# Expert stage of a fused audio layer: transposing the activated rows by one transfer per tile

### Which function is being tuned?

```python
def _L0_ffn_ref(hidden_states, ln1_w, ln2_w, Wq, Wk, Wv, Wo, Wr, Wg, Wu, Wd):
    ...
    logits = flat @ Wr
    probs = jax.nn.softmax(logits, axis=-1)
    topv, topi = jax.lax.top_k(probs, K)
    topv = topv / jnp.sum(topv, axis=-1, keepdims=True)
    w = jnp.sum(jax.nn.one_hot(topi, E, dtype=flat.dtype) * topv[..., None], axis=1)
    g = jnp.einsum('td,edf->etf', flat, Wg)
    u = jnp.einsum('td,edf->etf', flat, Wu)
    a = jax.nn.silu(g) * u
    o = jnp.einsum('etf,efd->etd', a, Wd)
    moe_out = jnp.einsum('te,etd->td', w, o).reshape(b, s, d)
    out = jnp.clip(residual + moe_out, -100.0, 100.0)
    return out
```

### What does the change do?

The four transposes on TensorE and the copies out of their PSUM banks go. ScalarE writes the high part of `ga` as float16 into the left half of a buffer `gas` (128 x 1024) in SBUF, VectorE the low part into the right half, and one transposing transfer, issued by ScalarE, writes both transposed into `gaT` (two buffers, by the tile's parity). ScalarE waits for VectorE's low part before it issues the transfer; a small operation, `take_wait`, stands ahead of the issue. The down products take all high x high and high x low pairs first and then the low x high ones, the same 12 matmuls as before. ScalarE's order becomes high part (i), transfer (i), SiLU (i + 1), output (i). The buffers of the late stage start at a multiple of 8 words.

```diff
--- before.py
+++ after.py
@@ -273,13 +273,16 @@
         fkey, fullest, after = (c2((NE,)) for _ in range(3))
         fmax, fe = c2((2,)), c2((2,))
 
-        EARLY_BUFFERS, LATE_BUFFERS = Carve(FREE_B), Carve(FREE_Z)
+        EARLY_BUFFERS, LATE_BUFFERS = Carve(FREE_B), Carve(-(-FREE_Z // 8) * 8)
         xin = [EARLY_BUFFERS((D,)) for _ in range(2)]
         meta = [EARLY_BUFFERS((XW - D,)) for _ in range(6)]
         xTh, xTl = ([EARLY_BUFFERS((DC, 128), f16) for _ in range(2)] for _ in range(2))
         gs = EARLY_BUFFERS((F,))
+        gaT = [LATE_BUFFERS((2 * FC, 128), f16) for _ in range(2)]
+        gaTh, gaTl = ([a[:, FC * n:FC * (n + 1)] for a in gaT] for n in range(2))
         ga = [LATE_BUFFERS((F,)) for _ in range(2)]
-        gaTh, gaTl = LATE_BUFFERS((FC, 128), f16), LATE_BUFFERS((FC, 128), f16)
+        gas = LATE_BUFFERS((2 * F,), f16)
+        gah, gal = gas[:, 0:F], gas[:, F:2 * F]
         yo = [LATE_BUFFERS((D,)) for _ in range(2)]
         zer = LATE_BUFFERS((XW,))
         cnt, ntil, ntil_now, mend, ones8, passed = (LATE_BUFFERS((NE,)) for _ in range(6))
@@ -324,9 +327,9 @@
         b_st_ps b_exp b_pv_ps b_CT b_ct_ps b_cx b_cxT_ps b_cxT b_o_ps
         c_stat c_y b_h2 b_h2_st b_ms2 b_r2 b_h2T_ps b_h2T
         b_lg_ps b_lmx b_lexp b_both b_cnt_ps b_dest b_scat b_h2_free
-        m_dve m_counts m_maps m_zero m_fill m_x0 m_x1 m_xT_ps0 m_xT_ps1 m_xT_high m_xT m_g_ps m_u_ps m_silu m_a m_aT_ps m_aT_high
+        m_dve m_counts m_maps m_zero m_fill m_x0 m_x1 m_xT_ps0 m_xT_ps1 m_xT_high m_xT m_g_ps m_u_ps m_silu m_a m_gah
         m_aT m_y_ps m_y m_meta0 m_meta1 m_meta2 m_meta3 m_gate m_sc0 m_sc1
-        f_dve f_out f_st f_h0 f_h1 f_h2 f_h3 f_h4 f_h5 f_h6 f_h7"""
+        m_gal f_out f_st f_h0 f_h1 f_h2 f_h3 f_h4 f_h5 f_h6 f_h7"""
         s = {n: sem(n) for n in names.split()}
 
         class Chain:
@@ -849,7 +852,7 @@
                 mm(o[:, 2], onesb[0:T, 0:T], both[0:T, 0], start=True, stop=False)
                 mm(o[:, 2], onesb[0:T, 0:T], both[0:T, 1], start=False, stop=True).then_inc(s["b_cnt_ps"], 1)
 
-            G, U, XT, AT, Y = 1, 2, 5, (7, 6), 4
+            G, U, XT, Y = 1, 2, 5, 4
 
             def m_transpose_x(par, use, to=XT):
                 pe.wait_ge((s["m_x0"], s["m_x1"])[par], use * 16)
@@ -871,19 +874,14 @@
                 if DC - 1 in chunks:
                     last.then_inc((s["m_g_ps"], s["m_u_ps"])[which], 1)
 
-            def m_transpose_a(i, par):
-                pe.wait_ge(s["m_a"], i + 1)
-                for c in range(FC):
-                    last = tr(bank(AT[c // 2], (2, 128))[:, c % 2], ga[par][:, 128 * c:128 * (c + 1)], ident)
-                last.then_inc(s["m_aT_ps"], 1)
-
-            def m_down(i, e):
-                pe.wait_ge(s["m_aT"], i + 1)
+            def m_down(i, par, e):
+                pe.wait_ge(s["m_aT"], i * 16 + 16)
                 pe.wait_ge(s["m_y"], i + 1)
                 for c in range(FC):
-                    for n, (ap, wp) in enumerate(((gaTh, WDH), (gaTh, WDL), (gaTl, WDH))):
-                        last = mm(bank(Y, (D,)), ap[:, c], flat(wp[:, ds(e, 1), c, :]),
-                                  start=(c == 0 and n == 0), stop=(c == FC - 1 and n == 2))
+                    for n, wp in enumerate((WDH, WDL)):
+                        mm(bank(Y, (D,)), gaTh[par][:, c], flat(wp[:, ds(e, 1), c, :]), start=(c == 0 and n == 0), stop=False)
+                for c in range(FC):
+                    last = mm(bank(Y, (D,)), gaTl[par][:, c], flat(WDH[:, ds(e, 1), c, :]), start=False, stop=(c == FC - 1))
                 last.then_inc(s["m_y_ps"], 1)
 
             def expert(i):
@@ -892,8 +890,6 @@
             def m_first_half(i, par, use, e):
 
                 m_up(i, par, e, 0)
-                if later(i):
-                    m_transpose_a(i - 1, 1 - par)
                 if use is not None:
                     pe.wait_ge(s["m_xT"], i + 1)
                     m_transpose_x(1 - par, use)
@@ -917,10 +913,6 @@
                 if final(c):
                     pe.wait_ge(s["m_xT"], i)
                     m_transpose_x(i % 2, i // 2 + 1)
-
-            def m_early_a(c, i):
-                if final(c):
-                    m_transpose_a(i, i % 2)
 
             def step(m1, k0, k1, k2, k3):
                 z_weigh_values(m1, 2)
@@ -945,7 +937,6 @@
                 c_output(m1, 1)
                 z_scores(k0, 11)
                 c_output(m1, 0)
-                m_early_a(m1, 0)
                 m_early_up(m1, 1, 0, 0)
                 z_scores(k0, 10)
                 a_project_q(k2)
@@ -995,7 +986,7 @@
 
                 e = dict(known or {0: expert(4 * j), 2: expert(4 * j + 2)})
                 for k in range(1, 5):
-                    m_down(4 * j + (k - 1), e[k - 1])
+                    m_down(4 * j + (k - 1), (k - 1) % 2, e[k - 1])
                     m_first_half(4 * j + (k + 1), (k + 1) % 2, None if last and k == 4 else 2 * j + (k + 4) // 2, e[k + 1])
                     if known is None:
                         for n in {1: (1, 3), 2: (4,), 3: (5,), 4: ()}[k]:
@@ -1008,9 +999,8 @@
             with pe.Fori(1, (TILES - 2) // 4 - 1) as j:
                 m_four_steps(j)
             m_four_steps((TILES - 2) // 4 - 1, last=True)
-            m_down(TILES - 2, expert(TILES - 2))
-            m_transpose_a(TILES - 1, 1)
-            m_down(TILES - 1, expert(TILES - 1))
+            m_down(TILES - 2, 0, expert(TILES - 2))
+            m_down(TILES - 1, 1, expert(TILES - 1))
 
 
         @block.scalar
@@ -1182,10 +1172,21 @@
                 act.wait_ge(s["m_a"], i)
                 A(gs, bank(1, (F,)), ACT.Silu, scale=meta_of(i, k)[:, RS - D:RS - D + 1]).then_inc(s["m_silu"], 1)
 
-            def m_copy_a(i):
-                act.wait_ge(s["m_aT_ps"], i + 1)
-                for n in range(2):
-                    A(gaTh[:, 2 * n:2 * n + 2], bank((7, 6)[n], (2, 128)), ACT.Copy).then_inc(s["m_aT_high"], 1)
+            def take_wait(word):
+                A(gate_v[:, word:word + 1], asc[0:1, 0:1], ACT.Copy)
+
+            def m_high(i, par):
+                act.wait_ge(s["m_a"], i + 1)
+                if later(i):
+                    act.wait_ge(s["m_aT"], i * 16)
+                A(gah, ga[par], ACT.Copy).then_inc(s["m_gah"], 1)
+
+            def m_low(i, par):
+                act.wait_ge(s["m_gal"], i + 1)
+                if later(i, 1):
+                    act.wait_ge(s["m_y_ps"], i - 1)
+                take_wait(1)
+                act.dma_start_transpose(gaT[par], gas).then_inc(s["m_aT"], 16)
 
             def m_out(i, k, round_, e=None):
 
@@ -1203,9 +1204,13 @@
                 if final(c):
                     m_silu(i, i, 0)
 
-            def m_early_a(c, i):
+            def m_early_high(c, i):
                 if final(c):
-                    m_copy_a(i)
+                    m_high(i, i)
+
+            def m_early_low(c, i):
+                if final(c):
+                    m_low(i, i)
 
             def m_table(c):
                 if final(c):
@@ -1223,12 +1228,13 @@
                 a_copy_x(k3)
                 a_bias(k3, 0)
                 a_bias(k3, 1)
-                m_early_a(k0, 0)
+                m_early_high(k0, 0)
                 c_squares(k0)
                 a_copy_values(k3)
                 a_scale_scores(k3)
                 z_exps(k1, 0, 1)
                 c_copy_h2(k0)
+                m_early_low(k0, 0)
                 m_early_silu(k0, 1)
                 z_exps(k1, 2, 3)
                 d_first_part(k2, 2)
@@ -1264,7 +1270,8 @@
                 for k in range(4):
                     i = 4 * j + k
                     if not (isinstance(i, int) and i == 0):
-                        m_copy_a(i)
+                        m_high(i, k % 2)
+                        m_low(i, k % 2)
                         m_silu(i + 1, (k + 1) % 4, j + (k + 1) // 4)
                         m_out(i, k, j, e)
 
@@ -1273,10 +1280,12 @@
             m_four_steps(1)
             with act.Fori(2, (TILES - 2) // 4) as j:
                 m_four_steps(j)
-            m_copy_a(TILES - 2)
+            m_high(TILES - 2, 0)
+            m_low(TILES - 2, 0)
             m_silu(TILES - 1, 1, TILES // 4)
             m_out(TILES - 2, 0, TILES // 4)
-            m_copy_a(TILES - 1)
+            m_high(TILES - 1, 1)
+            m_low(TILES - 1, 1)
             m_out(TILES - 1, 1, TILES // 4)
 
             for i in range(NPAIR):
@@ -1716,12 +1725,9 @@
                 V.scalar_tensor_tensor(ga[k % 2], bank(2, (F,)), meta_of(i, k)[:, RA - D:RA - D + 1], gs, ALU.mult,
                                        ALU.mult).then_inc(s["m_a"], 1)
 
-            def m_copy_a(i):
-                for n in range(2):
-                    dve.wait_ge(s["m_aT_high"], i * 2 + (n + 1))
-                    half = slice(2 * n, 2 * n + 2)
-                    last = V.tensor_tensor(gaTl[:, half], bank((7, 6)[n], (2, 128)), gaTh[:, half], ALU.subtract)
-                last.then_inc(s["m_aT"], 1)
```

(11 more changed lines are left out.)

### What did one profiled run look like?

How to read it: one execution, slowest core, us unless ns; L and a number is a source line. 1 busy time by engine, 2 the same in 40 slices (tenths; PEclk the granted TensorE clock), 3 DMA queues, 4 the chain that set the end, 5 groups by cost and what they waited for, 6 DMA issues and landing times.

```text
span 1005.0 us, 22354 instructions
## 1 busy us (share of the span) xinstructions
PE 904.3 (90%) x6397; PEld 590.7 (59%) x6398; DVE 695.5 (69%) x1928; ACT 528.0 (53%) x1153; POOL 332.4 (33%) x519
## 2 busy tenths in 40 slices
PE   7999965799999999999999978789999999999950
PEld 2787843556666666666656644456666666666630
DVE  6789734789999999999989877645444444545426
ACT  3877713367767666666676755533333333333320
POOL 1000002225444445554444342443333434333330
PEclk7999977799999999999999989999999999999985
DMA  6322100001001111110100224243333343333339
GB/s 162 112 84 78 50 1 0 2 2 34 27 25 29 29 32 32 32 29 25 27 27 26 72 73 127 77 93 60 58 56 62 54 64 54 60 57 60 58 47 312
DMA packets 67928, 58.00 MB, mean 58 GB/s; under 512 B 25245, under 2 KB 59583, under 8 KB 67888
## 3 DMA queue, kind: packets, MB, share of 16 engines
q1 hardware_dynamic: 43016, 33.47, 12.6%
q0 software_dynamic: 18416, 17.96, 11.0%
q10 hardware_dynamic: 6456, 6.06, 1.8%
HBM read 29.70 MB, written 27.18 MB: 57 GB/s over the span
## 4 chain that ended last, share of the span: by engine, by line
PE 76%; DVE 8%; DMA 5%; ACT 4%; issue 3%; SPq 1%; POOL 1%; POOLq 0%; DVEq 0%; ACTq 0%
PE bank L869 16%; PE bank L885 8%; PE bank L608 7%; PE bank L648 4%; PE bank L756 4%; PE bank L721 3%; PE bank L794 3%; PE bank L752 3%; PE bank L778 3%; PE bank L877 3%; PE bank L781 3%; PE bank L819 3%; PE bank L674 2%; DMA h_rows<-pool 2%; PE bank L803 2%
## 5 line engine op out<-in xcount | busy, mean ns | idle before, releaser
L869 PE MATMUL bank<-WH,pool 128*128 x560 | 190.7, 381 | 2.9 <-DVE pool L1710 2.9
L1723 DVE TENSOR_TENSOR pool<-bank,pool 128x256 f16<-128x256 f32 x140 | 52.9, 419 | 163.2 <-ACT pool L1188 153.7
L1584 DVE TENSOR_REDUCE pool<-bank 125x4 f32<-125x500 f32 x192 | 125.1, 673 | 12.8 <-PE bank L756 6.5
L2017 POOL DMA_INDIRECT h_rows<-pool x70 | 108.8, 1554 | 23.6 <-issue 22.5
L1139 ACT ACTIVATE pool<-bank 125x500 f32<-125x500 f32 x192 | 106.6, 614 | 8.5 <-PE bank L781 8.2
L885 PE MATMUL bank<-pool 128*128 x840 | 104.9, 274 | 4.0 <-DVE pool L1723 3.1
L869 PE MATMUL bank<-WL,pool 128*128 x280 | 106.7, 381 | 0.0
L1199 ACT ACTIVATE pool<-bank,pool 128x256 f32<-128x256 f32 x70 | 33.3, 475 | 128.4 <-PE bank L885 128.4
L885 PEld LDWEIGHTS bank<-pool 128*128 128x128 f16 x840 | 75.8, 97 | 37.6 <-issue 25.2
L1892 POOL TENSOR_TENSOR pool<-pool,mhalf 125x2 f32<-125x2 f32 x32 | 27.7, 864 | 209.7 <-DVE pool L1467 209.7
L1887 POOL TENSOR_TENSOR gate_p<-mhalf 1x1 f32<-1x1 f32 x134 | 27.3, 204 | 195.7 <-DMA h_rows<-pool 131.6
(11 more groups left out here) (277 smaller groups left out, 2006.4 us busy)
## 6 DMA issues: line engine op xcount, KB each, us to landing
pool<-x_rows SPq DMA_DIRECT2D x70, 128.0 KB, 2.2
pool<-in_L_ffn_Wg SPq DMA_DIRECT2D x16, 256.0 KB, 2.7
pool<-in_L_ffn_Wu SPq DMA_DIRECT2D x16, 256.0 KB, 3.0
pool<-in_L_ffn_Wd SPq DMA_DIRECT2D x8, 512.0 KB, 5.2
h_rows<-pool SPq DMA_DIRECT2D x16, 250.0 KB
pool<-h_rows SPq DMA_DIRECT2D x8, 448.0 KB
out<-pool ACTq DMA_DIRECT2D x8, 448.0 KB
x_rows<-pool SPq DMA_DIRECT2D x9, 134.0 KB, 3.1
```

Source lines behind the costliest of these rows:

```text
L869: last = mm(bank((G, U)[which], (F,)), xp[:, c], flat(wp[:, ds(e, 1), c, F * which:F * (which + 1)]), start=(c == 0 and n == 0), stop=(c = ...
L1584: V.tensor_reduce(heads_, bank(RING[n % 2], (2, 2, T), parts=T), AX.X, ALU.max).then_inc(s["b_s_max"], 1)
L1723: last = V.tensor_tensor(gaTl[:, half], bank((7, 6)[n], (2, 128)), gaTh[:, half], ALU.subtract)
L2017: P.indirect_dma_start(out=h2_rows, out_offset=bass.IndirectOffsetOnAxis(ap=meta_of(i, k).bitcast(i32)[:, NE:NE + 1], axis=0), in_=yo[par] ...
```

### How long did it take before?

| | |
|---|---|
| time, median of 3 (us) | 1010.64 (1010.56 to 1012.95) |
| profiled execution (us) | 1006.78, span 1005.0 |
| busy share: PE, DVE, ACT, POOL | 90%, 69%, 53%, 33% |
| stretch 660 to 760 us: PE, DVE, ACT, POOL busy (us of 100) | 99.67, 46.82, 36.46, 38.14 |
| granted TensorE clock, 660 to 760 us | 1.00 |
| slices 5 to 9 of 40, PE busy (tenths) | 9, 6, 5, 7, 9 |
| the same slices, granted clock (tenths) | 9, 7, 7, 7, 9 |
| transfers: packets, MB, GB/s | 67928, 58.00, 58 |

### Faster or slower?

The edit cost 22.1% of the run time.

| | before | after |
|---|---|---|
| time, median (us) | 1010.6 | 1233.4 |
| ratio, with its 95% interval | | 1.221 [1.217, 1.225] |
| profiled span (us) | 1005.0 | 1230.6 |
| period of a tile in the steady loop (us) | 4.61 | 7.82 |

The period is taken from the starts of the gate operation on VectorE: before, (947.4 - 702.8) / 53; after, (1099.6 - 700.8) / 51. Some 69 tiles at 3.21 us more are 221 us of the 223 us of the result, so practically all of it lies in the expert loop.

The account below looks back on a forecast made before the run. The matrix unit bounded the steady loop at 4.57 us a tile; the change makes a serial loop of 3.6 us plus a 4.2 us landing, period 7.8, +3.25 x 67 = +218, about 1230 us, range 1125 to 1380.

Parts of the forecast that it names:

- The loop was named: Expert loop: output waits for down products, these for the transfer, next high part for the output; period 7.8 us.
- the sum: Steady expert loop: 3.6 us plus a landing of 4.2 gives period 7.8, +3.25 x 67 = +218, about 1230 us.
- The landing: Transposing transfer from issue to landing, estimated at 4.2 us because rearranging two-byte values probably means many small pieces.
- The rest: Loop without landing: down products 1.33, to ScalarE 0.15, output 0.47, high 0.69, low 0.74, semaphores and small operation 0.25: 3.6 us.
- The down products: TensorE's piece of the serial loop, 1.33 us per tile; may lengthen with a granted clock of 0.7, no size given.
- The rival: Expert loop: transfer lands as a plain one of its size, 2.7 us; period 6.3, +117, 1128 us; chance 0.15.
- The gain on the other side: TensorE's chain: four removed transposes, 0.44 us per tile over 67 tiles; 981 us if the transfer stays off the loop.

### Why was the prediction right?

**The main cause of the measured outcome.** The transposing transfer, 3.8 us from issue to landing in the median, stands in a loop that runs once per tile: down products, output on ScalarE, high part of the next tile, low part on VectorE, transfer, down products. Nothing in it overlaps, because ScalarE makes the output of tile i before it starts on tile i + 1, and the output needs the down products, which need the landing. The period of a tile rose from 4.61 to 7.82 us and the time from 1010.6 to 1233.4 us. With the output moved behind the next tile's transfer on ScalarE, the same work took 1094.5 us, so 139 of the 223 us hung on that order. In another kernel the down products read the transposed rows of the tile before, and the buffer was doubled. Each tile then gets the wrong result, but the landing has a whole tile's time. That kernel took 1030.8 us: 203 of the 223 us hung on the wait for the landing.

**The loop was named, and the sum came out: 7.8 us forecast, 7.82 measured, 1230 us against 1233.4.** This closeness is partly luck, since two terms erred in opposite ways. The landing was put at 4.2 us and was 3.8 in the median, 3.7 in the mean. The rest was put at 3.6 us and is the remaining 4.1 us of the 7.82. In two successive rounds of the chain the down products, output and gaps, high part, low part take 2.20 + 0.58 + 0.63 + 0.70 and 1.64 + 0.50 + 0.63 + 0.70 us, with the small gaps 4.38 and 3.65 us. The oversized landing paid for undersized down products.

**The down products were the mis-sized term, and the clock is part of the reason.** The prediction took them at 1.33 us, their piece of the chain in a full stream. Standing alone, the 12 matmuls take 1.64 us until the last has ended, and 2.20 us where the clock had fallen. Two stretches of the trace after (columns: length in us, then busy us of PE, PEld, DVE, ACT, POOL with the number of instructions, then granted clock, DMA share, GB/s; the thirteenth matmul belongs to the next product):

```profile
905.29:907.49 2.20, 2.20 (x13) 1.58 (x14) 0.00 (x0) 0.00 (x0) 0.00 (x0) 0.70 0.24 61
913.05:914.69 1.64, 1.64 (x13) 1.27 (x14) 0.00 (x0) 0.00 (x0) 0.00 (x0) 1.00 0.04 3
```

Before the first, TensorE had been idle for 3.38 us, and part of the stretch ran at the lower level, 1.2 GHz (mean granted clock 0.70); before the second it had waited 1.66 us, and the clock was full, 2.4 GHz. The prediction said that the down products may lengthen and put no time on it.

**The landing: a guess just above its neighbours.** No transposing transfer stood in the trace of before. Plain transfers of 256 KB landed there in 2.7 us, accumulating ones of 128 KB in 4.0, and the prediction guessed 4.2 on the grounds of small pieces. The trace after has 1,056 packets for each transfer, so the pieces are small. With a plain transfer of the same 256 KB in its place, which has 144 packets, the landing was 2.5 us and the time 1140.8 us; with half of the bytes transposed the landing was 3.2 us and the time 1166.4 us. What the guess left out is what else is in flight. In the change a transfer issued 0.3 us behind GpSimd's accumulating transfer lands after 3.4 us in the mean, one issued 0.8 to 1.1 us behind it after 3.9, and with the output moved, which puts it 1.9 to 2.5 us behind, the same transfer lands in 2.7 to 3.2. The rival, that the transposing transfer lands like a plain one (1128 us), was wrong in its condition, and its price was near what the plain transfer gave. The Trainium skill (Advanced Engine Details and Errata, X-Bar Transpose (TRN2)) says that transposing transfers are as fast as regular ones; for the single transfer of 256 KB from SBUF to SBUF that is waited for here, the trace does not agree: 3.8 against 2.5 us in the median, and 3.4 against 2.3 where both are issued 0.3 us behind the accumulating one.

**The gain on the other side was oversized.** The prediction held that, if all the rest hid, taking four transposes of 0.44 us a tile off TensorE would give 981 us. A kernel in which neither the landing nor the issue on ScalarE stood in the way (down products on the rows of the tile before, transfers from SyncE's queue) took 1014.4 us against 1009.5 for the kernel before it, ratio 1.005 [1.003, 1.006]. So the 0.44 us were on the chain of the kernel before, and taking them off brought nothing there. What took their place is known in part. In the kernel before, GpSimd's accumulating transfers already ran at a distance of 4.60 us, just the period that a full TensorE showed, and 44 times in 54 GpSimd waited for one to land. In the kernel that took 1014.4 us, GpSimd waited for a landing only 17 times in 55, and the chain was 24% accumulating transfers, 12% loads of the rows, which SyncE issues behind a wait for such a transfer, and 46% TensorE's matmuls. TensorE waited 12.4 of 250 us in all. None of these was tried by itself, and the traffic of the transposing transfers may have its part, so what set the floor stays open. The step that failed is to read a removed piece of the chain as time won; the chain names one limit and is silent on the next. This did not touch the forecast, as the loop of 7.8 us lay above both.

**What did not matter.** The issue holds ScalarE's queue for 1.25 us, which looks like a price. With the transfers issued from SyncE's queue and nothing else changed the kernel took 1240.0 us, no less than the change. The hold ran beside the landing. It cost only once the landing was out of the loop: 1030.8 us with it on ScalarE, 1014.4 us with it on SyncE. Nor did VectorE's gate operation grow: it takes 750 ns, and took 742.

### What carries over to other kernels?

Before a stage is moved to a transfer, follow one item of work through every engine's order of instructions and look for the closed loop: a landing is hidden if the engines that it feeds have work of another item meanwhile, and it costs nearly all of its microseconds once per item if an engine in the loop works in strict order. Change the order and double the buffers first. The Trainium skill (DMA: Bandwidth & Descriptors, Rules for kernel authors) says to issue a transfer early and wait for it late. Here, waiting one tile later took away 203 of the 223 us, in a kernel that gives each tile the wrong result; the change of order that keeps the result took away 139. Read a landing transfer by transfer and beside what else is in flight, as its median can mix groups that differ by half a microsecond or more. And before work is taken off a full engine, look in the waits for a second series with nearly the same period, as the gain may end there.
